# Low part of the output weights on GpSimd in mid-pair, and the residual loaded through ScalarE's queue

### Which function is being tuned?

```python
S, D, H, KVH, HD, LAT = 1024, 512, 32, 8, 128, 128
q  = rope(x @ w_q)                       # 32 heads
k  = rope(x @ w_k);  v = x @ w_v         # 8 heads, each for 4 query heads
lk = rope((x @ w_lq) @ w_lk)             # 32 latent heads
lv = x @ w_lv
attn = causal_softmax(q @ k.T / sqrt(HD)) @ v      # float32
lat  = causal_softmax(q @ lk.T / sqrt(HD)) @ lv
x = layernorm(x + attn @ w_o + lat @ w_lo)
# then a small routed low-rank layer and a second layernorm
```

### What was edited?

GpSimd subtracts the two output-weight parts after normalising tiles 17 and 25 of a pair. ScalarE rounds them at the end of slots 16 and 24. VectorE no longer takes part in it. The residual's load is issued by ScalarE after the latent query's high part, and VectorE waits for it only ahead of the first addition into `acc`.

```diff
@@ -63,7 +63,8 @@
 
 
 OUT_PARTS = ("oa", "ob")
-OUT_AFTER = (9, 11)
+OUT_HI_SLOT = (16, 24)
+OUT_LO_TILE = (17, 25)
 
 
 UNITS = (
@@ -294,8 +295,6 @@
                 twice = probs[:, slot, 0:2 * ST * HALF].rearrange("p (t f d) -> p t f d", t=ST, f=2)
                 for f in range(2):
                     sp.dma_start(twice[:, :, f, :], table).then_inc(q["tab_in"], 16)
-            sp.wait_ge(q["x_lo_made"], CT)
-            sp.dma_start(acc[:], x).then_inc(q["res_in"], 16)
             with sp.Fori(0, GROUPS) as g:
                 for pair in range(PAIRS):
                     sp.wait_ge(q["wlk_lo_made"], SEED + per_pair(g, pair, 1, 0))
@@ -541,11 +540,11 @@
                 m = chunk_after(n)
                 act.wait_ge(q["pv_mm"], SEED + per_pair(g, pair, CHUNKS, m + 1))
                 hi(output_part(n)[0], product_of(n)).then_inc(q["o_hi_made"], 1)
-                if m in OUT_AFTER:
-                    part = OUT_AFTER.index(m)
-                    load_landed(act, g, f"{OUT_PARTS[part]}{pair}")
-                    src, h, _ = output_weights(part, pair)
-                    hi(h, src).then_inc(q["wo_hi"], 1)
+
+            def output_weights_hi(g, pair, part):
+                load_landed(act, g, f"{OUT_PARTS[part]}{pair}")
+                src, h, _ = output_weights(part, pair)
+                hi(h, src).then_inc(q["wo_hi"], 1)
 
             def probs_hi(g, pair, n):
                 half, first, q0 = part_of_pt(n)
@@ -576,6 +575,8 @@
             for n in range(2):
                 act.wait_ge(q["lq_mm"], n + 1)
                 hi(lq_hi[:, 512 * n:512 * n + 512], ps[:, 4 + n, :]).then_inc(q["lq_hi_made"], 1)
+            act.wait_ge(q["x_lo_made"], CT)
+            nc.scalar.dma_start(acc[:], x).then_inc(q["res_in"], 16)
 
             with act.Fori(0, GROUPS) as g:
                 for pair in range(PAIRS):
@@ -609,6 +610,8 @@
                             probs_hi(g, pair, k - T_LAG)
                         if EARLY <= k < TILES:
                             exponentials(g, pair, k)
+                        if k in OUT_HI_SLOT:
+                            output_weights_hi(g, pair, OUT_HI_SLOT.index(k))
 
             def roots(signal, made):
                 for half in range(2):
@@ -637,6 +640,7 @@
         def _(pool):
             pool.sem_inc(q["w_lo_pool"], SEED)
             pool.sem_inc(q["wlk_lo_made"], SEED)
+            pool.sem_inc(q["wo_lo"], SEED)
             chain = [0]
 
             def link(ins):
@@ -684,6 +688,11 @@
                         pool.wait_ge(q["inverted"], per_pair(g, pair, TILES, k + 1))
                         nc.gpsimd.tensor_tensor(b, b, inv_sum[:, k % 8:k % 8 + 1].to_broadcast([P, b.shape[-1]]),
                                                 ALU.mult).then_inc(q["normed"], 1)
+                        if k in OUT_LO_TILE:
+                            part = OUT_LO_TILE.index(k)
+                            src, h, l = output_weights(part, pair)
+                            pool.wait_ge(q["wo_hi"], per_pair(g, pair, len(OUT_PARTS), part + 1))
+                            nc.gpsimd.tensor_tensor(l, src, h, ALU.subtract).then_inc(q["wo_lo"], 1)
 
 
         @block.vector
@@ -691,7 +700,6 @@
             def lo(dst, src, h):
                 return nc.vector.tensor_tensor(dst, src, h, ALU.subtract)
 
-            dve.sem_inc(q["wo_lo"], SEED)
             dve.sem_inc(q["out_added"], SEED)
             xraw = acc[:].rearrange("p t n -> p (t n)").rearrange("p (c n) -> p c n", c=CT)
             dve.wait_ge(q["wlq_hi_made"], 1)
@@ -712,7 +720,6 @@
                     nc.vector.tensor_copy(sin_t[0:HALF, cols], ps[0:HALF, y, :]).then_inc(q["tab_made"], 1)
                     nc.vector.tensor_scalar(sin_t[HALF:P, cols], ps[HALF:P, y, :], -1.0, None, ALU.mult).then_inc(q["tab_made"], 1)
             dve.wait_ge(q["tab_made"], 6)
-            dve.wait_ge(q["res_in"], 16)
             dve.wait_ge(q["mask_made"], 1)
 
             def rope(g, pair, r):
@@ -764,11 +771,6 @@
                 h, l = output_part(n)
                 dve.wait_ge(q["o_hi_made"], per_pair(g, pair, CHUNKS, m + 1))
                 lo(l, product_of(n), h).then_inc(q["o_lo_made"], 1)
-                if m in OUT_AFTER:
-                    part = OUT_AFTER.index(m)
-                    src, h, l = output_weights(part, pair)
-                    dve.wait_ge(q["wo_hi"], per_pair(g, pair, len(OUT_PARTS), part + 1))
-                    lo(l, src, h).then_inc(q["wo_lo"], 1)
 
             with dve.Fori(0, GROUPS) as g:
                 for pair in range(PAIRS):
@@ -798,6 +800,8 @@
                             output_lo(g, pair, O_SLOT[k])
 
                     for y, t in enumerate(OUT_ORDER):
+                        if y == 0:
+                            dve.wait_ge(q["res_in"], 16)
                         dve.wait_ge(q["out_mm"], SEED + per_pair(g, pair, ST, y + 1))
                         nc.vector.tensor_tensor(acc[:, t, :], ps[:, y % 4, :], acc[:, t, :], ALU.add
                                                 ).then_inc(q["out_added"], 1)
```

### What did one profiled run look like?

The page is one execution under the profiler, slowest core; times in us unless marked ns, Lnnn a source line. Parts: engine busy times, 40 slices in busy tenths (PEclk is TensorE's granted clock), DMA queues, the critical chain, the costliest instruction groups (busy, mean ns, idle before and its releaser), DMA issues.

```text
span 2070.8 us, 39439 instructions
## 1 busy us (share of the span) xinstructions
PE 2000.7 (97%) x12640; PEld 1812.1 (88%) x12640; DVE 1418.5 (68%) x3388; ACT 1059.0 (51%) x2445; POOL 1059.7 (51%) x873
## 2 busy tenths in 40 slices
PE   6999999999999999999999999999999999999994
PEld 5988989898898988989899898988989899898983
DVE  5767757586685757857577685767757587585766
ACT  3644627366272644727356372654727456273641
POOL 4636455373653636545374654646455373653620
PEclk9999999999999999999999999999999999999997
DMA  5010010100101010000100001010010100100001
GB/s 173 1 44 1 22 35 1 44 1 22 35 10 35 2 55 1 20 26 1 56 1 22 24 1 55 1 40 5 22 35 1 44 1 22 35 1 31 2 11 41
DMA packets 19367, 50.86 MB, mean 25 GB/s; under 512 B 5824, under 2 KB 7872, under 8 KB 19008
## 3 DMA queue, kind: packets, MB, share of 16 engines
q1 hardware_dynamic: 19136, 48.00, 6.9%
HBM read 45.89 MB, written 2.10 MB: 23 GB/s over the span
## 4 chain that ended last, share of the span: by engine, by line
PE 45%; issue 29%; POOL 20%; DVE 3%; ACT 2%; POOLq 0%; DVEq 0%; ACTq 0%
POOL probs L685 14%; PE ps L334 14%; PE ps L336 13%; PE ps L335 13%; PE ps L420 4%; POOL probs L676 3%; POOL ql_lo L680 2%; POOL pt_lo L661 1%; DVE probs L752 1%; POOL k_lo L680 1%; ACT probs L563 1%; DVE stats L816 0%; DVE pt_lo L692 0%; ACT val_hi L534 0%; PE ps L512 0%
## 5 line engine op out<-in xcount | busy, mean ns | idle before, releaser
L685 POOL TENSOR_TENSOR probs<-probs,inv_sum 128x640 f32<-128x640 f32 (+7 forms) x512 | 586.4, 1149 | 458.8 <-DVE inv_sum L759 458.2
L752 DVE CUSTOM_DVE_ANT_0 probs<-ps,mask 128x640 f32<-128x640 f32 (+7 forms) x512 | 384.2, 753 | 141.4 <-PE ps L336 94.9
L563 ACT ACTIVATE probs<-probs,neg_max 128x640 f32<-128x640 f32 (+7 forms) x512 | 396.6, 775 | 104.7 <-DVE neg_max L752 94.4
L692 DVE TENSOR_TENSOR pt_lo<-ps,pt_hi 128x512 fp32r<-128x512 f32 (+3 forms) x768 | 397.9, 546 | 64.5 <-ACT pt_hi L534 62.5
L534 ACT ACTIVATE pt_hi<-ps 128x512 fp32r<-128x512 f32 (+3 forms) x768 | 346.4, 486 | 165.4 <-PE ps L420 162.5
L334 PE MATMUL ps<-pt_hi,val_hi 128*128 128x256 f32 x1216 | 353.8, 291 | 0.0
L420 PE MATMUL ps<-ident,probs 128*128 128x128 f32 x2304 | 338.4, 274 | 11.2 <-DVE pt_lo L692 9.1
L335 PE MATMUL ps<-pt_lo,val_hi 128*128 128x256 f32 x1216 | 342.7, 282 | 0.0
L336 PE MATMUL ps<-pt_hi,val_lo 128*128 128x256 f32 x1216 | 342.5, 282 | 0.0
L420 PEld LDWEIGHTS ps<-ident,probs 128*128 128x128 f32 x2304 | 272.1, 140 | 43.0 <-DVE pt_lo L692 18.2
L534 ACT ACTIVATE ql_hi<-probs 128x512 fp32r<-128x512 f32 x128 | 80.9, 632 | 422.1 <-POOL probs L676 422.1
(11 more groups left out here) (100 smaller groups left out, 4023.1 us busy)
## 6 DMA issues: line engine op xcount, KB each, us to landing
raw<-wo SPq DMA_DIRECT2D x32, 512.0 KB, 3.3
raw<-wq SPq DMA_DIRECT2D x16, 512.0 KB, 3.8
raw<-wlv SPq DMA_DIRECT2D x16, 512.0 KB, 3.8
raw<-wkv SPq DMA_DIRECT2D x8, 512.0 KB, 3.3
acc<-xT SPq DMA_DIRECT2D x4, 512.0 KB, 6.5
acc<-x SPq DMA_DIRECT2D x1, 2048.0 KB, 7.7
wlk_raw<-wlk SPq DMA_DIRECT2D x16, 128.0 KB, 3.1
out<-acc SPq DMA_DIRECT2D x8, 256.0 KB, 2.4
```

Source lines behind the costliest of these rows:

```text
L563: nc.scalar.activation(dst, dst, ACT.Exp, bias=neg_max[:, n % 8:n % 8 + 1], scale=-1.0, accum_out=row_sum[:, n % 8:n % 8 + 1]).then_inc(q[ ...
L685: nc.gpsimd.tensor_tensor(b, b, inv_sum[:, k % 8:k % 8 + 1].to_broadcast([P, b.shape[-1]]), ALU.mult).then_inc(q["normed"], 1)
L692: return nc.vector.tensor_tensor(dst, src, h, ALU.subtract)
L752: nc.vector.tensor_tensor_reduce(out=probs_of(n).rearrange("p (b n) -> p b n", b=b), in0=scores_of(n), in1=mask[:, S - w:S].rearrange("p ( ...
```

### How long did it take before?

| | before |
|---|---|
| median of 3 | 2071.97 us |
| profiled execution, its own time | 2072.64 us |
| span of its profile | 2070.8 us |
| TensorE busy | 2000.7 us (97%) |
| VectorE busy | 1418.5 us (68%) |
| ScalarE busy | 1059.0 us (51%) |
| GpSimd busy | 1059.7 us (51%) |
| GpSimd weight subtractions, L661, almost all 128x1024 or 128x512 | 48, mean 2029 ns |
| granted TensorE clock, 0 to 20, 20 to 30, 30 to 40 us | 1.00, 0.56, 0.93 |

### What was expected?

The prediction took TensorE to bound the kernel, so only its idle time could be won. Its terms, -5 - 12.5 - 2 + 2 = -17.5 us, gave 2055 us, 8 times in 10 between 2045 and 2065.

### Faster or slower?

New time over old: 0.9853, so faster.

The changed kernel takes 2041.43 us against 2071.97 us: a ratio of 0.9853 with a 95% interval of 0.9840 to 0.9866, or 30.5 us less.

What follows compares the result with a forecast made beforehand.

Steps and rivals of the forecast that it cites:

- The direction: Whole kernel: faster by over 0.2%, chance 0.89.
- the start: Kernel start: with the residual loaded behind the first query weights, ScalarE and TensorE begin earlier, 5 us won.
- a clock that a shorter idle stretch of TensorE would keep up: Kernel start, after TensorE's gap: less idleness may keep its clock higher, raising the gain from about 4 to 5 us.
- The step that failed: In each pair, VectorE's subtraction of the first output-weight part: probably costs tenths more per pair, 2 us in all.
- the opening step: Whole kernel: TensorE is busy for 2000.7 of 2070.8 us, so only its idle time can be won.
- The second part: In each pair, VectorE's 2.00 us on the second output-weight part delays transposes: 0.78 us of weight load, 12.5 us in all.
- the slack: GpSimd in each pair: 3.06 us between normalising the 896-wide tile and its transposes, so little should reach TensorE.
- the allowance: In the pairs: 2 us lost to what is added, GpSimd's two subtractions and ScalarE's copies in the middle.
- The rival: GpSimd at the chosen slots: without slack all 32 subtractions reach TensorE, 65 us against 19 won, 2118 us; slower: chance 0.04.
- the one visible wait: In each pair, transposes behind the second output-weight part start late: 0.57 us of TensorE, 0.78 us of its weight load.

### Why was the prediction right in its direction and too small?

**Main cause.** The gain is 30.5 us, 2071.97 to 2041.43 us. Some 24 to 26 us of it come from the pairs: a subtraction of the output weights held VectorE's queue for 2.0 to 2.3 us, twice a pair, and the row maxima and low parts behind it, for which TensorE waits, came late. With VectorE doing the same subtraction at the new place, the kernel took 2065.53 us, as much as with the residual's load moved alone (2064.59 us). So it is the engine that brought the gain; the new place alone, with VectorE, brought none.

**Part of each such block was VectorE waiting for GpSimd.** Neither the prediction nor any expectation saw this. In the kernel before, a subtraction as large took VectorE 1.22 us at the start, while GpSimd was idle; in the pairs it ran into a normalisation:

```profile
7.41 1.22 DVE L692 TENSOR_TENSOR x_lo<-acc,x_hi 128x1024 fp32r<-128x1024 f32 x1 [2.64 <-ACT x_hi L534]
...
366.79 1.68 POOL L685 TENSOR_TENSOR probs<-probs,inv_sum 128x896 f32<-128x896 f32 x1 [1.17 <-DVE inv_sum L759]
367.27 2.28 DVE L692 TENSOR_TENSOR val_lo<-raw,val_hi 128x1024 fp32r<-128x1024 f32 x1 [0.24 <-ACT val_hi L534]
```

The normalisation ends at 368.47 and the subtraction at 369.55, 1.08 us later. All 32 of the kernel before began during a normalisation and ended 1.08 us behind its end, so 0.8 to 1.1 us of each went by in waiting. The change took the wait away together with the work. No run put the whole subtraction on VectorE at a time when GpSimd is idle, so whether part of the gain could be had that way is open. VectorE was busy for 14.67 of 16 us in the late slots of this pair (364 to 380 us) before, and for 12.06 of 16 us in about the same slots after the change (the third busy time in this row):

```profile
354.00:370.00 16.00, 16.00 (x123) 14.97 (x121) 12.06 (x35) 11.35 (x28) 10.26 (x9) 1.00 0.10 34
```

**The direction and the start were right.** The forecast gave the start 5 us, from the first weights landing behind the 2 MB residual. With the residual moved alone the kernel took 2064.59 us against 2070.32 us: 5.7 us; beside the moved weights it was worth 4.0 us (2044.53 less 2040.51 us). Of the 5 us, 1 us was for a clock that a shorter idle stretch of TensorE would keep up. That is borne out in part: the granted clock stayed at 1.00 with the residual moved alone, but in the profile of the change it was 0.72 over 20 to 26 us, after 2.90 us of idleness.

**The step that failed: the first weight part was priced at 2 us, as "tenths more per pair".** It measured 9.6 us: with the first part alone moved the kernel took 2055.02 us against 2064.59 us. The trace of before had the two waits behind it. In its timeline, the weight loads for the next scores and for the next transposes, in the pair that the prediction looked at:

```profile
371.21 0.19 PEld L334 LDWEIGHTS ps<-k_hi,ql_hi 128*128 128x128 f32 x1 [0.30 <-DVE neg_max L752]
...
375.35 0.88 PEld L420 LDWEIGHTS ps<-ident,probs 128*128 128x128 f32 x8 [0.34 <-DVE pt_lo L692]
```

Behind 2.28 us of VectorE at 367.27 us, TensorE lost 0.30 us at the first and 0.34 us at the second, 4 us later. Over 16 pairs that is 10.2 us. TensorE's own idle column shows neither; the weight loads' column does. The likely reason is that the modelled ends of matmuls cover gaps so short. So the opening step, that only TensorE's idle time can be won, failed too: its busy time fell by 15.8 us, about half of the gain, with the same 12640 matmuls. The row maxima were left out and so was the second, later wait that one delay left behind it.

**The second part was nearly right.** It was priced at 16 x 0.78 = 12.5 us and measured 14.5 us (2055.02 less 2040.51 us).

**What was added costs nothing, where 2 us were allowed.** ScalarE's copies in the middle: with these alone moved beside the residual, 2063.72 us against 2064.59 us. GpSimd's subtractions: made twice in the changed kernel, 2039.34 us against 2040.51 us. That little would reach TensorE was right, but the slack was read from the wrong tile. The 3.06 us belong to tile 24, which GpSimd finishes ahead of the subtraction behind tile 25. What counts is tile 26, whose normalisation in the kernel before starts at 366.79 (in the rows above), after 1.17 us of waiting, and ends at 368.47. Its transposes:

```profile
372.73 0.93 PE L420 MATMUL ps<-ident,probs 128*128 128x128 f32 x7
```

That is 1.17 + 4.26 = 5.4 us of room; behind tile 17 it is 5.6 us in the same way. Two subtractions of 2.4 us fit and three don't: with each made three times TensorE waited 1.9 us for GpSimd at each of 32, and the kernel took 2120.77 us. The subtraction itself was also put too low, at 2.03 us where it takes 2.40 us.

**The sum.** Forecast: 5 + 12.5 + 2 - 2 = 17.5 us. Measured: 5.7 + 14.5 + 9.6 = 29.8 us in that comparison (2070.32 to 2040.51 us), where each term already has in it what its move adds. Of the difference of 12.3 us, 7.6 us belong to the first part, 2 us to the second, 2 us to the allowance and 0.7 us to the start.

**The rival, that GpSimd would have no slack at the chosen tiles (2118 us), did not come about.** Three subtractions in place of one do come out like that. GpSimd is more sensitive to a deadline than to a place: with the two parts after tiles 27 and 31 the kernel took 2060.07 us because the first output product waited 1.0 us per pair for the last one; after tiles 27 and 29 it took 2038.70 us.

### What carries over to other kernels?

When TensorE is 97% busy, price a delay on a helping engine in TensorE's weight-load column and follow it over the next few tiles: one 2 us block here cost two waits or one long one, and all of them together twice what the one visible wait said. Ask whether the length of a block is work or waiting: compare it with the same instruction at a time when the other engines are idle. Look for an engine that waits for inputs, and add to that wait the time until what it makes next is read; if the sum is longer than the work to be moved, that engine can take it even where it is slower at it. Give the moved work a place that ends ahead of its first reader, and don't judge a queue's room by its average: on GpSimd, idle for almost half of the span, a second 2.4 us was free and a third was paid in full.

### What did the runs show of the hardware?

- The 128x1024 subtraction took GpSimd 2.39 to 2.41 us (32 times, 2403 ns in the mean), not the 2.03 us that the prediction took from a group which mixed it with 128x512. The rows of the group after the change:

```profile
L665 POOL TENSOR_TENSOR pt_lo<-raw,pt_hi 128x1024 fp32r<-128x1024 f32 (+1 forms) x48 | 96.7, 2030 | 241.5 <-ACT pt_hi L533 241.5
L695 POOL TENSOR_TENSOR val_lo<-raw,val_hi 128x1024 fp32r<-128x1024 f32 x32 | 76.9, 2403 | 0.0
```

- VectorE took 1.22 us for a subtraction of this size while GpSimd was idle, so GpSimd is about half as fast at it. In the pairs VectorE took 2.00 to 2.28 us for it in the kernel before, 2.17 to 2.29 us in the middle of the pairs, and 2.60 us with only ScalarE's copies moved early: each of these began during a GpSimd normalisation and ended 1.08 us after it.
- Moved to GpSimd, the work slowed neither engine's other instructions: GpSimd's normalisation took 1149 ns in the mean before and 1150 after, VectorE's row maximum 753 and 754, its low parts of the probabilities 546 and 548. These two of VectorE read one operand from PSUM (`ps`), the output weights' subtraction reads both from SBUF. The Trainium skill, in "Perfetto Trace Analysis", section "Optimizing Scalar/DVE Operations", warns that offloading between GpSimd and VectorE might not help, because they share a read port of SBUF. Here the offloading was worth 24 to 26 us. The traces agree that the two get in each other's way: the 1.08 us above are that of a VectorE subtraction which had to let a GpSimd instruction end first, and moving it ended that wait. The same section says that breaking up instructions may let other engines go on sooner where VectorE causes bubbles without being saturated; four pieces won 5.8 us of 25 here, in a stretch where VectorE was 91% busy, its waits for GpSimd counted as busy.
- After 6.80 us of idleness TensorE worked at half clock for 5.7 us; after 2.63 us, with the residual alone moved, the granted clock was 1.00 from 20.00 to 31.40 us. The length of the gap alone does not tell which: of the eleven profiles with the residual moved, all with 2.6 to 3.3 us of idleness there, two show 1.00 over 20 to 26 us, eight 0.72 and one 0.50.
